# Adapter with gathered rows (4 transfers, 8 narrow products, one stacked product) and scores as three products of high and low parts

## Chip, core and metric

One core of one Trainium2 chip. The metric is the device time of one execution in microseconds (us); lower is better.

## What is computed

Four layers are added to x (64 batch elements of 64 tokens of 512 features), one after the other. Layers 1 and 3 matter here.

```
x  = x + L0(x)                                   # a 64x64 matrix per element, picked by a number
# L1: attention over a paged cache, 257 blocks of 16, window 256
q, k, v = x Wq, x Wk, x Wv;  q, k: rms norm, rope
k, v go into the cache;  scores = q k^T * SCALE, masked to the window
x  = x + softmax(scores) v Wo
x  = x + (x W2[id] + b2[id])                     # L2: an expert per element
# L3: a dense layer and an adapter of rank 16 per element
x  = x + x W3^T + ((x A[idx]^T) B[idx]^T) * s[idx]   # 8 adapters
```

## The kernel before

All tensors are f32. Stage one (`pa`, to about 290 us) computes L0, q, k and v for 32 pairs of batch elements (128 token rows) and writes x1, turned queries and new keys and values to DRAM. It also loads the late weights (Wo, W3, A, B) and splits each into a high part (type fp32r) and a low part, so that a product of two split operands is three fast products: high x high, high x low, low x high (`exact_products`, L87 to L94).

Stage two (`pb`) is a loop over pairs, unrolled by two, with a queue written out by hand for each engine. In the body for pair p an engine works on three pairs at once: attention for p, the output product, x2 and the expert for q = p - 1, and x3 and layer 3 for r = p - 2. Semaphores tie the engines together.

Attention of a pair is 4 calls of `scores(pr, j)` (j is batch element b = j // 2 and head group gp = j % 2), each with two products on halves of the rows (64 rows each) into banks 0 and 1: `QB` (queries) by `KT` (turned keys), both f32, 336 columns (SPAN). An f32 product is issued as two instructions, an fp32r product as one. DVE's `masked(pr, u)` adds the mask FM and takes the maximum, ACT's `exp` follows, DVE's `norm` divides, PE's `turn` transposes, ACT's `probs` copies to PT, PE's `values` multiplies with the values, ACT's and DVE's `heads` make the high and low parts OTH and OTL. PE's `keys` transposes the keys of one j into bank 4, and ACT's `keys` copies them to KT.

Layer 3 for r: PE's `turn_x(XB3)` transposes x3 into bank 7. ACT copies it to XTH3 (high part, L1258), DVE subtracts to get XTL3 (low part, L1344). `dense3_high` (L1522) needs XTH3 only, `adapter` (L1484) needs both and multiplies with all 8 adapters' A at once: 4 x 3 products of 128 columns, giving 128 rows = 8 adapters x rank 16. DVE's L1353 multiplies by `adapt` (a mask with the scaling, zero for all adapters but the element's own), L1358 and L1301 split the result to XAH and XAL. `dense3_low` (L1528) and `adapted_sum` (L1489, 3 products of 512 columns with B) end the sum in bank 6, and DVE's `out_sum` adds x3.

The order of PE's body: scores(0), turn_x(XB3), turn 6 and 7 of q, keys, dense3_high, adapter, values(3) of q, scores(1), turn 0 and 1, keys, dense3_low, adapted_sum, output of q, values(0), scores(2), turn_x(XB2), turn 2 and 3, keys, half of expert, values(1), scores(3), turn 4 and 5, keys of the next pair, the other half of expert, values(2). Expert, values and adapter of the new kernel work on halves of the columns (64 each).

SP issues the transfers of a body in this order: queries and masks of the next pair, W2 of one element (1 MB), the output's store, x1, bias rows, W2 of the other element. POOL issues 12 indirect transfers for the pages of keys and values.

Of the kernel before, what the change touches and what calls it, by code (L numbers as in the profile page):

```python
# [10 lines left out]
F32 = mybir.dt.float32  # L11
# [9 lines left out]
P = 128  # L21
# [75 lines left out]
def build(nc, t, out):  # L97
    ctx = ExitStack()
    with ctx:
# [13 lines left out]
        tabw_d = nc.dram_tensor("tabw_scratch", [NB, WSLOTS], F32).ap()  # L113

# [15 lines left out]
        adapt = sb("adapt", [P, NB])  # L130
# [5 lines left out]
        NWL = KC * D * 2 + KC * P + D  # L136
        wlh = sb("wlh", [P, NWL], F32R)
        wll = sb("wll", [P, NWL], F32R)

        def late(tile, which):  # L140

            a, n = {"wo": (0, D), "w3": (KC * D, D), "a": (2 * KC * D, P), "b": (2 * KC * D + KC * P, D)}[which]
            k = 1 if which == "b" else KC
            return tile[:, a:a + k * n].rearrange("p (k n) -> p k n", k=k)
# [25 lines left out]
        s_wl = sem("late_split")  # L170
        s_xth = sem("x1t_high")
# [32 lines left out]
        with pa:  # L204
# [4 lines left out]
            wlr = sa("wlr", [P, NWL])  # L209
# [71 lines left out]
            phys = flat[:, 0:SPAN].rearrange("p (m u) -> p m u", u=BLOCK)  # L281
            none, some = (trig[0:CH, 3 + i, :, :].rearrange("p b c -> p (b c)")[:, 0:NCH * NB] for i in range(2))
            ew, twb = wlr[0:NB, 0:NW], wlr[0:NB, NW:2 * NW]
            trb = wlr[0:NB, 2 * NW:2 * NW + NB * SLOTS].rearrange("p (b s) -> p b s", s=SLOTS)
            adi = sa("adi", [P, NB], I32)
            adf = sa("adf", [P, NB])
# [5 lines left out]
            N_SMALL = 6  # L292
# [36 lines left out]
            def _(dve):  # L329
# [53 lines left out]
                def indices():  # L383
# [96 lines left out]
                    step(v.tensor_scalar(pns[:, :], pni[:, :], 4, None, ALU.arith_shift_right))  # L480
# [3 lines left out]
                    step(v.tensor_copy(adf[:, :], adi[:, :]))  # L484
                    yield
                    step(v.tensor_scalar(adapt[:, :], adf[:, :], pnf[:, 0:1], scal[:, 0:1], ALU.is_equal, ALU.mult))
# [134 lines left out]
                def late_low(i):  # L621
                    def run():
                        dve.wait_ge(s_wlh, i + 1)
                        part = slice(i * 1024, (i + 1) * 1024)
                        split(wlh[:, part], wll[:, part], wlr[:, part]).then_inc(s_wl, 1)
                    return run

# [7 lines left out]
                between.update({21: go_on(1), 23: go_on(2), 26: go_on(4)})  # L635
                between.update({27: late_low(0), 28: late_low(1), 29: late_low(2),
                                31: in_turn(late_low(3), late_low(4))})
# [4 lines left out]
            def _(sp):  # L642
# [18 lines left out]
                for dst, src in (  # L661
# [4 lines left out]
                    (adi[:, :], t["ad"].partition_broadcast(P)),  # L666
# [3 lines left out]
                sp.dma_start(eid[:, :], t["id"].rearrange("(o b) -> o b", o=1)).then_inc(s_wlate, 16)  # L670
                blocks(1)
# [43 lines left out]
                def late_weights(*loads):  # L715
                    def run():
                        sp.wait_ge(s_lw, 3)
                        for dst, src in loads:
                            sp.dma_start(dst, src).then_inc(s_wlate, 16)
                    return run  # L720

                sp.wait_ge(s_const, N_CONST)
                bodies(sp, body, {
                    12: tables_out,
# [3 lines left out]
                    25: late_weights((late(wlr, "a"), t["aT"].rearrange("(k p) n -> p k n", p=P)),  # L728
                                     (late(wlr, "b")[:, 0, :], t["bT"]))})
                store_qt(PAIRS - 1)  # L730
                sp.wait_ge(s_x1o, 16 * PAIRS)
# [97 lines left out]
            def _(act):  # L829
# [22 lines left out]
                def late_high(i):  # L852
                    def run():
                        act.wait_ge(s_wlate, 16 * 5)
                        part = slice(i * 1024, (i + 1) * 1024)
                        copy(wlh[:, part], wlr[:, part]).then_inc(s_wlh, 1)
                    return run

# [24 lines left out]
                def body(p):  # L883
# [17 lines left out]
                    if has_pair(p):  # L901
# [6 lines left out]
                       {26: in_turn(late_high(0), late_high(1))} | {p: late_high(p - 25) for p in (27, 28, 29)})  # L908
# [105 lines left out]
        with pb:  # L1014
# [9 lines left out]
            KT = [sbt(f"KT{i}", [P, GP, SPAN]) for i in range(2)]  # L1024
# [20 lines left out]
            XAM = sbt("XAM", [P, 2, T])  # L1045
            XAH = sbt("XAH", [P, P], F32R)
            XAL = sbt("XAL", [P, P], F32R)
# [10 lines left out]
            s_kt = sem("kt_ready")  # L1058
# [21 lines left out]
            s_xt3 = sem("x3t_ready")  # L1080
            s_xa = sem("xa_done")
# [81 lines left out]
            def _(sp):  # L1163
# [20 lines left out]
                def body(pr, attention, dense, adapted):  # L1184
# [21 lines left out]

                    if isinstance(p, int) and p == 0:
# [440 lines left out]
```

## Time and profile before

| | |
|---|---|
| median of 3 runs | 1105.84 us (1093.63 to 1112.4) |
| the profiled execution | 1100.0 us |
| its span, first to last instruction | 1098.2 us |
| mean granted TensorE clock | 0.975 |
| PE / DVE / ACT / POOL busy | 92% / 60% / 49% / 49% of the span |
| DMA | 196.16 MB, mean 179 GB/s |

Engines: PE is the matrix engine (PEld its weight loads), DVE the vector engine, ACT the scalar engine, POOL and SP issue transfers. A row of a timeline has start and length in us, engine, line, operation, output<-inputs, shape and count; in brackets stands the idle time before it and what ended it. A row of a stretch has its length and then, for each engine, busy us (instructions).

### The profile page before, as it was taken

How to read it: one execution, taken by the hardware profiler on the slowest of the kernel's cores; microseconds unless marked ns; L12 is line 12 of the kernel's file. 1: busy time of each engine (PE TensorE's matmuls, PEld its weight loads, DVE VectorE, ACT ScalarE, POOL GpSimd, SP SyncE). 2: the span in 40 equal slices, each digit the busy share in tenths (PEclk: the TensorE clock that was granted, in tenths of full speed). 3: DMA queues.
4: the chain of work that ended last, by engine and by line, in shares of the span. 5: the costliest groups of instructions: out<-in, count | busy, mean ns of one | idle time of the engine just before them, and what ended most of it. 6: DMA issues, size and time to landing. Idle time of an engine off the chain costs nothing.

```text
span 1098.2 us, 24011 instructions
## 1 busy us (share of the span) xinstructions
PE 1010.2 (92%) x6438; PEld 717.1 (65%) x6438; DVE 657.6 (60%) x1928; ACT 542.2 (49%) x1337; POOL 542.1 (49%) x597
## 2 busy tenths in 40 slices
PE   7998999999469999899999898999999999999998
PEld 6676777677346666666666666666666666666666
DVE  5899897667435555555555465555555565555553
ACT  4347776575344454454444454545444544444451
POOL 3554544358555455454555455445554645554500
PEclk9999999999679999999999999999999999999999
DMA  4343443455356676566666666566666657665641
GB/s 134 114 152 119 150 143 119 154 189 164 125 177 189 189 232 209 171 196 214 203 190 204 191 208 200 180 223 193 199 215 205 200 181 230 192 197 179 203 145 67
DMA packets 95337, 196.16 MB, mean 179 GB/s; under 512 B 31346, under 2 KB 40114, under 8 KB 87110
## 3 DMA queue, kind: packets, MB, share of 16 engines
q1 hardware_dynamic: 63942, 149.49, 42.0%
q0 software_dynamic: 30784, 44.16, 14.4%
q10 hardware_dynamic: 576, 2.10, 0.5%
q8 instruction: 15, 0.25, 0.1%
q14 instruction: 20, 0.16, 0.0%
HBM read 195.08 MB, written 33.56 MB: 208 GB/s over the span
## 4 chain that ended last, share of the span: by engine, by line
PE 57%; another core or an unknown queue 6%; DVE 4%; issue 3%; ACT 3%; DVEq 0%; ACTq 0%
PE bank L93 13%; PE bank L1476 8%; PE bank L1438 8%; PE bank L1451 7%; PE bank L1430 6%; PE bank L1526 5%; PE bank L1406 4%; PE bank L1417 3%; PE bank L1530 2%; ACT PR L1240 1%; DVE SM L1307 1%; DVE XB L1329 1%; DVE PR L1318 0%; DVE XBB L1382 0%
## 5 line engine op out<-in xcount | busy, mean ns | idle before, releaser
L1307 DVE CUSTOM_DVE_ANT_0 SM<-bank,FM 128x336 f32<-128x336 f32 x256 | 129.8, 507 | 80.0 <-PE bank L1430 34.1
L1240 ACT ACTIVATE PR<-SM,nb 128x336 f32<-128x336 f32 x256 | 146.8, 581 | 18.3 <-issue 13.8
L1132 POOL DMA_INDIRECT KVE<-in_pool,idxs_e x90 | 93.4, 1037 | 120.0 <-PE bank L1451 100.7
L1132 POOL DMA_INDIRECT KV<-in_pool,idxs x96 | 98.8, 1030 | 100.5 <-PE bank L1451 79.2
L1231 ACT ACTIVATE PT<-bank 112x384 f32<-112x384 f32 x256 | 112.8, 488 | 66.8 <-PE bank L1438 34.9
L1476 PE MATMUL bank<-W,XT 128*64 128x512 f32 x512 | 126.0, 614 | 12.7 <-ACT XT L1231 12.7
L1142 POOL DMA_INDIRECT KVE<-kv_scratch,idxs_e x93 | 93.1, 1001 | 78.1 <-DMA KVE<-in_pool,idxs_e 49.9
L1142 POOL DMA_INDIRECT KV<-kv_scratch,idxs x96 | 96.2, 1002 | 61.6 <-issue 32.6
L1438 PE MATMUL bank<-ident,PR 128*112 128x128 f32 x768 | 112.1, 284 | 7.1 <-DVE PR L1318 5.2
L93 PE MATMUL bank<-wqh,XTH 128*128 128x512 f32 x256 | 106.2, 415 | 9.3 <-DVE XTL L500 6.8
L1430 PE MATMUL bank<-KT,QB 64*128 64x336 f32 x512 | 109.6, 506 | 4.9 <-issue 2.2
L1438 PEld LDWEIGHTS bank<-ident,PR 128*112 128x112 f32 x768 | 85.1, 136 | 41.9 <-DVE PR L1318 21.5
L93 PE MATMUL bank<-wqh,XTL 128*128 128x512 f32 x256 | 101.6, 397 | 0.0
L93 PE MATMUL bank<-wql,XTH 128*128 128x512 f32 x256 | 101.2, 395 | 0.0
L1231 ACT ACTIVATE XT<-bank 128x512 f32<-128x512 f32 x32 | 19.1, 597 | 159.9 <-PE bank L1406 147.9
L1318 DVE TENSOR_SCALAR PR<-PR,rinv 128x336 f32<-128x336 f32 x256 | 91.3, 399 | 4.5
L780 POOL TENSOR_TENSOR RT<-RT,SW 128x384 f32<-128x384 f32 x31 | 31.4, 1013 | 121.0 <-DVE SW L509 121.0
L1315 DVE RECIPROCAL rinv<-rs 128x2 f32<-128x2 f32 x128 | 20.7, 162 | 104.1 <-ACT PR L1240 101.3
L1476 PEld LDWEIGHTS bank<-W,XT 128*64 128x64 f32 x512 | 31.7, 138 | 61.3 <-issue 48.8
L1231 ACT ACTIVATE OTH<-bank 128x256 fp32r<-128x256 f32 x64 | 24.4, 381 | 94.8 <-PE bank L1451 92.8
L1301 DVE TENSOR_TENSOR OTL<-bank,OTH 128x256 fp32r<-128x256 f32 x64 | 27.1, 424 | 68.3 <-ACT OTH L1231 66.3
L1451 PEld LDWEIGHTS bank<-PT,KVE 112*64 112x64 f32 x768 | 44.4, 139 | 35.2 <-issue 21.5
(201 smaller groups left out, 2234.8 us busy)
## 6 DMA issues: line engine op xcount, KB each, us to landing
W<-in_w SPq DMA_DIRECT2D x64, 1024.0 KB
FM<-mask SPq DMA_DIRECT2D x64, 168.0 KB
X<-in_x SPq DMA_DIRECT2D x32, 256.0 KB
x_scratch<-X SPq DMA_DIRECT2D x32, 256.0 KB, 2.0
qt_scratch<-QT SPq DMA_DIRECT2D x32, 256.0 KB
QB<-qt_scratch SPq DMA_DIRECT2D x32, 256.0 KB
XB<-x_scratch SPq DMA_DIRECT2D x32, 256.0 KB
BB<-in_b SPq DMA_DIRECT2D x64, 128.0 KB
```

The lines of the kernel that those rows point to most:

```text
L93: last = mm(out, l, r, start=start and i == 0, stop=stop and i == len(todo) - 1)
L1132: pool.indirect_dma_start(out=KV[k][:, c, :], out_offset=None, in_=t["pool"], in_offset=bass.IndirectOffsetOnAxis(ap=idxs[k][:, c:c + 1], ...
L1142: pool.indirect_dma_start(out=KV[k][:, c, :], out_offset=None, in_=kv_d, in_offset=bass.IndirectOffsetOnAxis(ap=idxs[k][:, NCH + c:NCH + c ...
L1231: return nc.scalar.activation(dst, src, ACT.Copy)
L1240: nc.scalar.activation(PR[u % 2][:, :], SM[u % 2][:, :], ACT.Exp, bias=nb[:, u:u + 1], scale=SCALE, accum_out=rs[:, u:u + 1]).then_inc(s_e, 1)
L1307: v.tensor_tensor_reduce(out=SM[u % 2][:, :], in0=bank[u % 2][:, 0:SPAN], in1=FM[k][:, :], scale=1.0, scalar=-3e38, op0=ALU.add, op1=ALU.m ...
L1318: v.tensor_scalar(PR[g2][:, :], PR[g2][:, :], rinv[:, 2 * j + g2:2 * j + g2 + 1], None, ALU.mult).then_inc(s_pn, 1)
L1430: mm(bank[g2][:, 0:SPAN], QB[pr.par][rows, b, 2 * gp:2 * gp + 2, :].rearrange("p c t -> p (c t)"), KT[b][rows, gp, :], start=True, stop=Tr ...
L1438: last = nc.tensor.transpose(bank[2 + u % 2][0:CH, c * P:(c + 1) * P], PR[u % 2][:, c * CH:(c + 1) * CH], ident[:, :])
L1451: last = mm(bank[5][g2 * HD:(g2 + 1) * HD, gp * P:(gp + 1) * P], KV[2 * pr.par + b][:, c, (G + g) * HD:(G + g + 1) * HD], PT[g2][:, c, :], ...
L1476: last = mm(bank[6][half * T:(half + 1) * T, :], XT2[:, k, half, :], W2[pr.par][half][:, k * D:(k + 1) * D], start=(k == 0), stop=(k == KC ...
L1526: mm(bank[6][:, :], XTH3[:, k, :], w[:, k, :], start=k == 0 and w is w3_h, stop=False)
```

## The change

Scores: KT and QB are split into high and low parts (KTH, KTL, QBH, QBL, fp32r). ACT's copies write the high parts (`keys`, and a new `queries_high`), DVE has new subtractions `keys_low` (4 a body) and `queries_low` (1 a body), and a call of scores has three products per half.

Adapter: A is laid out by adapter, each 16 rows four times, in SBUF (AS); B is scaled and split in stage one and stored in DRAM as high, high, low, low. SP gets four more transfers a body: A of each element's adapter (AG, 128 KB each) and B (BG, 128 KB each). `adapter` is 4 x 2 products f32 of 64 columns, on XT3, an exact copy of the turned x3. ACT now writes XT3, and XTH3 is a cast of DVE. `sel` (by row group) makes XA, whose rows hold high and low parts in turn, so that one fp32r product with BG has all four terms. The output product is cut in two around it.

```diff
@@ SP
+                    def adapter_columns(q):
+                        numbers = [sp.value_load(aid[0:1, bass.ds(q * 2 + b, 1)], min_val=0, max_val=NA - 1)
+                                   for b in range(2)]
+                        wait(sp, s_xa, q)
+                        for b, e in enumerate(numbers):
+                            sp.dma_start(AG[:, b, :], AS[:, :, :, :].rearrange("p (e k) s r -> p e (k s r)", e=NA)
+                                         [:, bass.ds(e, 1)].rearrange("p o c -> p (o c)")).then_inc(s_ag, 16)
+                        wait(sp, s_l3, q)
+                        for b, e in enumerate(numbers):
+                            sp.dma_start(BG[b * T:(b + 1) * T, :].bitcast(F32), bs_d[bass.ds(e, 1)]
+                                         .rearrange("o g r n -> (o g r) n")).then_inc(s_bg, 16)
...
                     if adapted:
                         store(p - 2)
+                    if dense:
+                        adapter_columns(p - 1)
@@ ACT
-                    copy(KT[b][:, gp, :], bank[4][:, 0:SPAN]).then_inc(s_kt, 1)
+                    copy(KTH[b][:, gp, :], bank[4][:, 0:SPAN]).then_inc(s_kt, 1)
+
+                def queries_high(pr):
+                    act.wait_ge(s_qin[pr.par], at(pr.i, 16, 15))
+                    wait(act, s_s, 8 * (pr.n - 1))
+                    copy(QBH[pr.par][:, :, :, :], QB[pr.par][:, :, :, :]).then_inc(s_qh, 1)
...
-                        copy(XTH3[:, :, :].rearrange("p k t -> p (k t)"), bank[7][:, :]).then_inc(s_xt3h, 1)
+                        copy(XT3[:, :, :].rearrange("p k t -> p (k t)"), bank[7][:, :]).then_inc(s_xt3f, 1)
...
                         heads(p, 0)
+                        if not last_pair(pr):
+                            queries_high(pr.move(1))
@@ DVE
+                def keys_low(pr, b, gp):
+                    dve.wait_ge(s_kt, at(pr.n, 4, 2 * b + gp))
+                    low(KTL[b][:, gp, :], bank[4][:, 0:SPAN], KTH[b][:, gp, :]).then_inc(s_ktl, 1)
...
                     if adapted:
+                        dve.wait_ge(s_xt3f, at(r, 1, 0))
+                        wait(dve, s_l3, r)
+                        v.tensor_copy(XTH3[:, :, :], XT3[:, :, :]).then_inc(s_xt3h, 1)
                         dve.wait_ge(s_xt3h, at(r, 1, 0))
...
+                        keys_low(pr, 0, 1)
                         norm(p, 0)
...
+                        xa = bank[1 if last_dense(p) else 7][:, 0:T]
+                        v.tensor_copy(XAH[:, :], xa).then_inc(s_xah, 1)
+                        v.tensor_scalar(XAM[:, :], xa, sel[:, 1:2], None, ALU.mult).then_inc(s_xam, 1)
...
+                        for b in range(2):
+                            rows = slice(b * T, (b + 1) * T)
+                            v.scalar_tensor_tensor(XA[rows, rows], XAH[rows, :].bitcast(F32), sel[rows, 0:1],
+                                                   XAM[rows, :], ALU.mult, ALU.add).then_inc(s_xal, 1)
@@ PE
+                    products = ((QBH, KTH), (QBH, KTL), (QBL, KTH))
+                    for i, (queries, turned) in enumerate(products):
+                        for g2 in range(2):
+                            rows = slice(g2 * HD, (g2 + 1) * HD)
+                            last = mm(bank[g2][:, 0:SPAN],
+                                      queries[pr.par][rows, b, 2 * gp:2 * gp + 2, :].rearrange("p c t -> p (c t)"),
+                                      turned[b][rows, gp, :], start=i == 0, stop=i == 2)
...
+                    for k in range(KC):
+                        for b in range(2):
+                            rows = slice(b * T, (b + 1) * T)
+                            last = mm(bank[of][rows, 0:T], AG[:, b, k * T:(k + 1) * T], XT3[:, k, rows],
+                                      start=k == 0, stop=k == KC - 1, skip_group_check=True)
...
+                    mm(bank[of][:, :], XA[:, :], BG[:, :], start=False, stop=True).then_inc(s_l3, 1)
```

The order on DVE at the start of a body, ahead of the low part of x3 (SM is a masked score tile, XTH and XTL are the parts of the turned x3, PR the probabilities). Before:

```order
L1307 ISA SM,mx<-bank,FM 128x336
L1307 ISA mx 128x1
L1311 TENSOR_SCALAR nb<-mx 128x1
L1343 REGISTER_ALU
L1301 TENSOR_TENSOR XTL<-bank,XTH 128x512
L1315 RECIPROCAL rinv<-rs 128x2
```

Now:

```order
L1375 ISA SM,mx<-bank,FM 128x336
L1375 ISA mx 128x1
L1379 TENSOR_SCALAR nb<-mx 128x1
L1414 REGISTER_ALU
L76 REGISTER_ALU
L1416 CAST XTH<-XT 128x512
L1361 TENSOR_TENSOR XTL<-XT,XTH 128x512
L1364 ISA
L1361 TENSOR_TENSOR KTL<-bank,KTH 128x336
L1383 RECIPROCAL rinv<-rs 128x2
```

The cast to XTH3 has come in behind the masked scores, and a key subtraction ahead of the normalising.

The order on DVE in the last third of a body, from the head subtraction OTL on (QBL is the low part of the next pair's queries). Now:

```order
L1361 TENSOR_TENSOR OTL<-bank,OTH 128x4x64
L1368 REGISTER_ALU
L1361 TENSOR_TENSOR QBL<-QB,QBH 128x512
L1460 ISA
L1462 TENSOR_TENSOR XBB<-XB,BB 128x512
...
L1364 ISA
L1361 TENSOR_TENSOR KTL<-bank,KTH 128x336
L1397 TENSOR_TENSOR XB<-bank,XBB 128x512
L1383 RECIPROCAL rinv<-rs 128x2
L1386 TENSOR_SCALAR PR<-PR,rinv 128x336 x2
```

Between XBB and the key subtraction stand masked(6) and masked(7), as before; the query subtraction ahead of them and the key subtraction ahead of x3 (L1397) are new.

## Rows read from the trace of the kernel before

**Rows 1.** Stretch 400 to 1000: busy us (instructions) by engine, TensorE clock, DMA share, GB/s.

```profile
400.00:1000.00 600.00, 563.78 (x3997) 391.40 (x3997) 329.38 (x1132) 282.11 (x787) 309.94 (x344) 0.99 0.65 199
```

**Rows 2.** Timeline of PE, one body: start us, us, instruction.

```profile
758.41 0.84 PE L1430 MATMUL bank<-KT,QB 64*128 64x336 f32 x4
...
760.54 0.48 PE L1526 MATMUL bank<-wlh,XTH 128*128 128x512 f32 x1
...
762.47 0.22 PE L93 MATMUL bank<-XTH,wlh 128*128 128x128 f32 x1
...
763.85 0.88 PE L1451 MATMUL bank<-PT,KVE 112*64 112x128 f32 x12
...
767.37 0.40 PE L93 MATMUL bank<-wlh,XAH 128*128 128x512 f32 x1
...
768.06 0.39 PE L93 MATMUL bank<-wlh,OTH 128*128 128x512 f32 x1
...
776.58 0.55 PE L1430 MATMUL bank<-KT,QB 64*128 64x336 f32 x2
...
780.95 0.83 PE L1430 MATMUL bank<-KT,QB 64*128 64x336 f32 x4
```

**Rows 3.** Timeline of PE: first scores of pairs 4 and 30.

```profile
390.81 0.83 PE L1430 MATMUL bank<-KT,QB 64*128 64x336 f32 x3
...
1024.56 0.55 PE L1430 MATMUL bank<-KT,QB 64*128 64x336 f32 x2
```

**Rows 4.** PE's waits, 340 to 1060: total us, times, longest.

```profile
PE bank L1406 <- DVE XB L1329: 13.8, 11, 2.2
PE bank L1476 <- ACT XT L1231: 12.7, 13, 2.0
```

**Rows 5.** Timeline 699.9 to 702.3: POOL issues, ACT and DVE start late.

```profile
699.95 0.98 POOL L1142 DMA_INDIRECT KV<-kv_scratch,idxs  x1 [0.41 <-issue]
...
700.02 0.66 PE L1406 MATMUL bank<-ident,XB 128*128 128x128 f32 x4
...
702.10 0.60 ACT L1231 ACTIVATE XT<-bank 128x512 f32<-128x512 f32 x1 [5.85 <-PE bank L1406]
702.16 0.51 DVE L1307 CUSTOM_DVE_ANT_0 SM<-bank,FM 128x336 f32<-128x336 f32 x1 [2.38 <-remote]
```

**Rows 6.** A wait of PE, and the stretch 456 to 460 behind it.

```profile
455.90 0.66 PE L1406 MATMUL bank<-ident,XB 128*128 128x128 f32 x4 [2.49 <-DVE XB L1371]
...
456.00:460.00 4.00, 4.00 (x19) 2.62 (x21) 1.09 (x6) 3.14 (x8) 0.00 (x0) 0.57 0.70 262
```

**Rows 7.** One call of scores: PEld's loads; PE's next instruction.

```profile
705.35 0.30 PEld L1430 LDWEIGHTS bank<-KT,QB 64*128 64x128 f32 x4 [0.17 <-issue]
...
706.12 0.32 PE L1438 MATMUL bank<-ident,PR 128*112 128x128 f32 x1
```

**Rows 8.** Timeline of DVE around the same body's start and end.

```profile
757.94 0.69 DVE L1329 TENSOR_TENSOR XB<-bank,XBB 128x512 f32<-128x512 f32 x1 [0.84 <-PE bank L1476]
758.55 0.15 DVE L1315 RECIPROCAL rinv<-rs 128x2 f32<-128x2 f32 x1
...
759.43 0.51 DVE L1307 CUSTOM_DVE_ANT_0 SM<-bank,FM 128x336 f32<-128x336 f32 x1
...
760.94 0.68 DVE L1301 TENSOR_TENSOR XTL<-bank,XTH 128x512 fp32r<-128x512 f32 x1
...
778.08 0.68 DVE L1382 TENSOR_TENSOR XBB<-XB,BB 128x512 f32<-128x512 f32 x1
778.68 0.50 DVE L1307 CUSTOM_DVE_ANT_0 SM<-bank,FM 128x336 f32<-128x336 f32 x1
```

**Rows 9.** Timeline of ACT: the copy of the first element's heads.

```profile
705.49 0.38 ACT L1231 ACTIVATE OTH<-bank 128x256 fp32r<-128x256 f32 x1 [0.59 <-PE bank L1451]
```

**Rows 10.** Groups of DVE by form: xcount | busy us, mean ns | idle before.

```profile
L1311 DVE TENSOR_SCALAR nb<-mx 128x1 f32<-128x1 f32 x256 | 39.4, 154 | 8.9
...
L1358 DVE CAST XAH<-XAM 128x128 fp32r<-128x128 f32 x32 | 7.3, 227 | 1.1
```

More of the change, by code:

```diff
@@ L281, in build @@
             phys = flat[:, 0:SPAN].rearrange("p (m u) -> p m u", u=BLOCK)
+            BSH, BSL = (trig[:, :, :, :].rearrange("p a b c -> p (a b c)")[:, i * D:(i + 1) * D].bitcast(F32R)
+                        for i in range(2))
             none, some = (trig[0:CH, 3 + i, :, :].rearrange("p b c -> p (b c)")[:, 0:NCH * NB] for i in range(2))
@@ L720, in late_weights, with store_b @@
                     return run
+                def store_b():
+                    sp.wait_ge(s_wl, 3)
+                    for g in range(4):
+                        sp.dma_start(bs_d[:, g], (BSH, BSL)[g // 2].bitcast(F32)).then_inc(s_bso, 16)
                 sp.wait_ge(s_const, N_CONST)
                 bodies(sp, body, {
+                    30: store_b,
                     12: tables_out,
@@ L1389, in body @@
                         masked(pr, 7)
+                    if attention and not last_pair(pr):
+                        keys_low(pr.move(1), 0, 0)
                     if dense:
@@ L1424, in scores @@
                     if j == 0:
-                        pe.wait_ge(s_qin[pr.par], at(pr.i, 16, 15))
-                    pe.wait_ge(s_kt, at(p, 4, j))
+                        pe.wait_ge(s_ql, at(p, 1, 0))
+                    pe.wait_ge(s_ktl, at(p, 4, j))
                     wait(pe, s_mx, p * 8 + 2 * j)
-                    for g2 in range(2):
-                        rows = slice(g2 * HD, (g2 + 1) * HD)
-                        mm(bank[g2][:, 0:SPAN],
-                           QB[pr.par][rows, b, 2 * gp:2 * gp + 2, :].rearrange("p c t -> p (c t)"),
-                           KT[b][rows, gp, :], start=True, stop=True).then_inc(s_s, 1)
+                    products = ((QBH, KTH), (QBH, KTL), (QBL, KTH))
[5 more added lines that the diff above has]
+                                      turned[b][rows, gp, :], start=i == 0, stop=i == 2)
+                            if i == 2:
+                                last.then_inc(s_s, 1)
                 def turn(p, u):
@@ L1561, in body @@
                     if adapted:
-                        dense3_low()
+                        dense3_low(r)
+                    if dense:
+                        if adapted:
+                            pe.wait_ge(s_xah, at(r, 1, 0))
+                            pe.wait_ge(s_xam, at(r, 1, 0))
+                        output(q, 0, 2)
+                    if adapted:
                         adapted_sum(r, 6)
                     if dense:
-                        if adapted:
-                            pe.wait_ge(s_xam, at(r, 1, 0))
-                        output(q, 0, KC)
+                        output(q, 2, KC)
                     if attention:
```

123 lines of the change are left out of this document (78 added, 45 removed).

## Prediction

> **What bounds the kernel now.** I read first the stretch from 400 to 1000 us [rows 1]: 600 us of the second stage in steady state, where PE is busy for 563.8 us (94%) at a granted clock of 0.99, DVE for 329 (55%), ACT for 282 (47%) and the DMA engines for 65%. PE is the bound. Next the timeline of PE over one body (one pair of batch elements) in which nothing went wrong: from the first scores at 758.41 to those of the next pair at 780.95 it took 22.54 us, with no wait [rows 2]. Then the same distance over many bodies: pair 4 begins at 390.81 and pair 30 at 1024.56, 26 bodies in 633.75 us, 24.38 each [rows 3]. So 1.84 us of a mean body, some 53 us over the 29 bodies of this kind, is no work of PE. PE's waits name the largest parts, 13.8 us in 11 waits for x3 (DVE) and 12.7 us in 13 waits for the turned x2 (ACT) [rows 4]. The timeline of one of these shows what they are: four transposes end at 700.68, POOL has issued an indirect transfer at 699.95, and both ACT and DVE, which wait for different things, start only at 702.10 and 702.16 [rows 5]. DVE's wait is put down to an unknown queue ("remote"). Two engines freeze together for about 1.4 us beside a DMA issue; I call this a freeze. Its cause isn't shown.
>
> **PE's work in the change.** Each call of scores now goes from one f32 product to three fp32r products per half of the rows. Before, the call takes 0.77 us to the next instruction (705.35 to 706.12), with four weight loads within its first 0.30 us [rows 7]. An fp32r product of 512 columns takes (762.47 - 760.54) / 8 = 0.24 us here [rows 2], so one of 336 some 0.16. An f32 one of the same shape is issued as two instructions, and 4 loads and 4 matmuls on two halves of the rows that run side by side make the 0.77. If the halves still run side by side, three steps of 0.16 replace what was two of some 0.28 (half of 0.77 less a first load and a change of shape): 0.48 for 0.56, and with shorter pieces between them I take 0.65 for 0.77, a gain of 0.12. If they don't, it is six steps, 0.96 + 0.2 = 1.15, a loss of 0.38. No fp32r product on half the rows is in the trace, so both ends stay; I take the first, since the f32 ones do it.
>
> The adapter goes from 12 fp32r products to 8 f32 ones on 64 columns, 16 instructions. Before: 763.85 - 762.47 = 1.38 us [rows 2]. The value products, also f32 on halves of the columns, are the nearest: 12 instructions of 128 columns in 0.81, 0.068 each. Sixteen of half that length lie between 16 x 0.034 = 0.54 and 16 x 0.068 = 1.08; I take 0.60, near the shape that is streamed: gain 0.78. The product with B goes from 3 of 512 columns (768.06 - 767.37 = 0.69 us [rows 2]) to one, 0.22: gain 0.47. Over a body PE loses 4 x 0.12 + 0.78 + 0.47 = 1.73 us of 22.54.
>
> The Trainium skill ("TensorE: Matmul & The Clock Gate", Part 3, what overlaps and what doesn't) says that a weight load overlaps a running matmul only where the row group differs, which speaks against three short products on the same rows: each would wait for its own load. By that rule a call costs 3 x (0.11 + 0.14) + 0.1 = 0.85 us, an estimate from the page's load time of columns / 1.2. The trace is against it: all four loads of a call are over within 0.30 us [rows 7], while its matmuls take 0.84 us [rows 2].
>
> **What is late next.** The gain counts only if PE stays the bound. The change puts work on DVE exactly where PE waits. The high part of the turned x3, which was ACT's copy, is now a DVE cast that stands behind masked(0) and masked(1). Before, PE reached the first product that reads XTH3 2.13 us after the first scores (760.54), and DVE got past both masked steps at 760.94, that is later [rows 2, 8]. With the cast there, PE must wait. And before masked(6) and masked(7) stands the subtraction for the queries, behind them one for keys, then x3, which PE needs for its turn. The chain of the new kernel, from step starts where one instruction follows another:
> - From the end of values(1) on PE (the start of scores(3)): ACT's head copy starts 0.14 later (705.49 against 705.35) [rows 7, 9], takes a step of 0.33, then the query copy of 512 columns and its signal 0.65: 1.12.
> - DVE: query subtraction 0.61 (a step like 757.94 to 758.55), XBB 0.60 (778.08 to 778.68), masked(6) and (7) 1.51 (759.43 to 760.94), key subtraction of 336 columns 0.43 (the masked step of the same size takes 0.51 in full, and a step is 0.08 less than the full time, as 0.61 for 0.69), x3 0.61, the last normalising 0.88 (758.55 to 759.43), masked(0) and (1) 1.51 [rows 8]: 6.15.
> - The cast. A copy of 128 columns takes 227 ns and a one-column instruction of one source 154 [rows 10], 0.57 ns a column, so 512 take 0.45, and 0.05 for the signal: 0.50. Its bounds are 0.23 and the 0.69 of a subtraction of the same size.
>
> Together 1.12 + 6.15 + 0.50 = 7.77 us in which PE's own work (scores(3) to the keys of the next body) is shorter and doesn't count. The rest of the circle is PE from the first XTH3 product to the end of values(1): 776.58 - 760.54 = 16.04 [rows 2], less the adapter 0.78, B 0.47 and two calls of scores 0.24, which is 14.55. The circle is 22.32 us, against 22.54: it gains 0.22 us a body where PE's sum alone gains 1.73. The 1.5 us difference will be PE waiting, most of it ahead of the first XTH3 product.
>
> The speed of the cast is a place for the Trainium skill ("VectorE: DVE Perf Modes", the perf-mode tier table): one-source f32 work from SBUF to SBUF goes at twice the rate, two-source work doesn't. The 0.57 ns a column of the one-source row agrees; a subtraction of 512, two sources, takes 0.68 [rows 8]. At the single rate the cast would take some 0.2 us more, and the circle 22.5, no gain at all.
>
> **Other edits.** The key subtractions ahead of scores(1), (2) and (3) are covered: PE turns these keys a whole stage of products before it reads them (dense3_high and the adapter, dense3_low and the output, the expert's half). I cost them at nothing, and at 0.43 each where that cover is gone. The adapter's own DVE steps are four for three, all smaller: nothing. Stage one loses half a split (4 parts and one of 512 columns for 5) and gets a broadcast copy of 2048 elements on ACT and a store of 1 MB: 1 us. SP issues 4 more transfers a body, 0.5 MB; at 199 GB/s [rows 1] a body of 24.38 us moves 4.85 MB now, so 10% more. The two of A are asked for behind the output's store, about half a body before their use, and PE never waits for a weight tile now, so the bytes cost nothing directly. But freezes come beside DMA issues: 10% more of 53 us is 5 us. It could be 0, or 10 if they go with the number of issues (on SP and POOL 21 a body, 25 after).
>
> **The sum.** The circle holds for some 29 bodies: 29 x -0.22 = -6.4. Stage one +1, freezes +5: about 0. The profiled execution took 1100.0 us (span 1098.2 and 1.8 around it), 5.8 below the median of the three runs. I predict **1100 us**, half a per cent below that median, where about 2% (22 us) is what a measurement can tell from no change.
>
> **Rivals.**
> - PE stays the bound and the cast is hidden: then -1.73 x 29 = -50, with +6 for the rest 1056 us. For it speaks that PE is at 94%; against it that DVE was past masked(1) only 0.40 us after PE had begun on XTH3, before anything was added.
> - The halves of the rows don't run side by side in fp32r. Two calls lie on the circle: 22.32 + 2 x 0.50 = 23.32, or +0.78 a body over before: 1100 + 23 + 6 = 1129 us.
> - Loads that don't overlap. Four loads on two halves take 0.30 us, 0.15 for each step [rows 7]; if the second and third product each wait for their load, a call costs 0.30 more than I take and the circle 0.60: 22.92 us a body, 0.38 over before, 1100 + 11 + 6 = 1117 us. That all four loads are over long before the last matmul speaks against it. It is the mechanism of the skill's rule on loads named above.
> - Slower: the clock. After a wait of 2.49 us ending at 455.90 the stretch from 456 to 460 has a granted clock of 0.57, near the lower of the two levels (1.2 of 2.4 GHz) [rows 6]; that is 4 x 0.43 = 1.7 us lost. The new kernel waits about 1.2 us ahead of the XTH3 products in every body, right behind the place where x3's freezes (11 of them) already stop PE. If such a stretch comes in 25 of 29 bodies, with all of the wait and more freezes, it is +43: 1143 us. It decides from 17 bodies on (1128 us). Against it: a granted clock of 0.99 over 600 us leaves room for some five such stretches now (9 us lost at most) [rows 1], and 1.2 us is shorter than the wait shown.
>
> **Chances.** Forecast 0.50 (own range 1080 to 1118); PE-bound 0.16; no side by side 0.10; loads 0.07; clock 0.10; the rest, freezes that double, 0.07. The case of a PE-bound body and the low end of the forecast (an adapter of 0.54, a score of 0.6 us, no more freezes) give faster by over 2% (below 1084) 0.23. Slower (above 1128) is the clock, half of no side by side and half of the freezes: 0.19. Within 2%: 0.58. The range goes from the PE-bound case to the row case: 1058 to 1132.
>
> **What would show it.** Right: the first XTH3 product waits about 1.2 us for DVE's cast in nearly every body; PE's share in the steady part falls to some 90%; an undisturbed body takes 22.3 us; a call of scores takes 0.65, the adapter 0.60, the product with B 0.22. Wrong: no such wait, or bodies of 21 us; a scores call over 1 us; a granted clock below 0.95 in the steady part; a wait for the gathered A or B.

## Result and the profile after

The changed kernel takes 1137.5 us (median of 10 executions, 1119.8 to 1150.0) against 1099.4 us for the kernel before (10 executions, 1090.2 to 1112.4): ratio 1.029, 95% interval 1.0225 to 1.0362. The ratios, here and below, leave out executions that are over 1.5% above the fastest of the same kernel, and the medians keep them. The forecast was 1100, no change, with a range from 1058 to 1132. It is slower, and outside the range.

The page of the changed kernel (its profiled execution took 1138.3 us), busy time of each engine and the DMA total:

```profile
span 1136.5 us, 25742 instructions
PE 980.6 (86%) x6758; PEld 703.3 (62%) x6758; DVE 751.0 (66%) x2155; ACT 561.9 (49%) x1370; POOL 537.4 (47%) x597
DMA packets 109694, 213.99 MB, mean 188 GB/s; under 512 B 33284, under 2 KB 49732, under 8 KB 101464
```

The steady part, which answers to [rows 1], and PE's waits in it, which answer to [rows 4]:

```profile
400.00:1000.00 600.00, 513.44 (x4043) 362.18 (x4042) 379.00 (x1236) 279.37 (x768) 290.99 (x328) 0.97 0.72 210
```

```profile
PE bank L1619 <- DVE XTH L1416: 30.1, 21, 4.3
PE bank L1489 <- DVE XB L1397: 13.8, 11, 2.6
PE bank L1515 <- issue: 11.8, 18, 2.8
PE bank L1489 <- DVE XB L1448: 10.5, 11, 1.8
PE bank L1563 <- ACT XT L1283: 8.9, 7, 2.7
```

PE fell from 94% to 86% (513.4 of 600 us), and DVE rose by 50 us. The largest wait is the predicted one, for the cast XTH; but its longest is 4.3 us where 1.2 was expected, and the old waits for x3 (XB) and the turned x2 (XT) are still there. In stage one PE works as before, 266.1 us of the first 290 us for 265.0, but the first scores start at 296.54 us for 293.80, 2.7 us later.

Now PE over one body of the changed kernel in which nothing went wrong (pair 27; [rows 2] is the like of before). Lines are left out:

```profile
989.04 0.42 PE L1515 MATMUL bank<-KTH,QBH 64*128 64x336 f32 x2 [0.21 <-issue]
989.29 0.32 PE L1515 MATMUL bank<-KTL,QBH 64*128 64x336 f32 x2
989.45 0.32 PE L1515 MATMUL bank<-KTH,QBL 64*128 64x336 f32 x2
989.70 0.65 PE L1489 MATMUL bank<-ident,XB 128*128 128x128 f32 x4
...
992.22 0.50 PE L1619 MATMUL bank<-wlh,XTH 128*128 128x512 f32 x1 [0.92 <-issue]
...
994.26 0.69 PE L1577 MATMUL bank<-XT,AG 128*64 128x64 f32 x16
994.78 0.83 PE L1538 MATMUL bank<-PT,KVE 112*64 112x128 f32 x12
...
999.52 0.40 PE L1584 MATMUL bank<-BG,XA 128*128 128x512 f32 x1
999.75 0.39 PE L93 MATMUL bank<-wlh,OTH 128*128 128x512 f32 x1
...
1006.77 0.42 PE L1515 MATMUL bank<-KTH,QBH 64*128 64x336 f32 x2
...
1011.28 0.42 PE L1515 MATMUL bank<-KTH,QBH 64*128 64x336 f32 x2 [0.18 <-issue]
```

From scores to scores 22.24 us (predicted 22.32). The three products of a call of scores take 989.70 - 989.04 = 0.66 us (0.65), the adapter 994.78 - 994.26 = 0.52 (0.60), the product with B 0.23 (0.22), the wait ahead of the first XTH product 0.92 (1.2). PE's part of the circle, from the first XTH product to scores(3), takes 1006.77 - 992.22 = 14.55 us (14.55). DVE at the same place:

```profile
991.65 0.15 DVE L1379 TENSOR_SCALAR nb<-mx 128x1 f32<-128x1 f32 x1
991.74 0.43 DVE L1416 CAST XTH<-XT 128x512 fp32r<-128x512 f32 x1
992.20 0.69 DVE L1361 TENSOR_TENSOR XTL<-XT,XTH 128x512 fp32r<-128x512 f32 x1
```

The cast takes 0.43 us (0.45). So every price of work was right within 0.1 us. The mean body isn't such a body: pair 4 starts at 394.48 and pair 30 at 1066.38, 671.90 / 26 = 25.84 us against 24.38 [rows 3], which is 1.46 x 29 = 42 us over the 29 bodies. Between these two pairs alone the changed kernel loses 671.90 - 633.75 = 38.2 us, all of the 38.3 by which the two profiled spans differ. What was predicted wrong lies between the clean body and the mean one: that part went from 1.84 us a body to 25.84 - 22.24 = 3.60, in the freezes.

### The profile page after: what moved, and what is told of

Read it like the earlier page. It is cut to its first block and busy times, and to the rows that moved or that the text cites. A ratio compares the mean times of both kernels' runs of the same rounds, so it can differ in the third digit from the quotient of the medians.

```text
span 1136.5 us, 25742 instructions
## 1 busy us (share of the span) xinstructions
PE 980.6 (86%) x6758; PEld 703.3 (62%) x6758; DVE 751.0 (66%) x2155; ACT 561.9 (49%) x1370; POOL 537.4 (47%) x597
## 5 line engine op out<-in xcount | busy, mean ns | idle before, releaser
L1170 POOL DMA_INDIRECT KV<-in_pool,idxs x96 | 95.5, 995 | 110.7 <-PE bank L1538 81.0
L1283 ACT ACTIVATE XT<-bank 128x512 f32<-128x512 f32 x64 | 38.2, 598 | 213.1 <-PE bank L1489 181.4
L1170 POOL DMA_INDIRECT KVE<-in_pool,idxs_e x90 | 89.7, 997 | 108.4 <-PE bank L1538 82.8
L1283 ACT ACTIVATE PT<-bank 112x384 f32<-112x384 f32 x256 | 112.6, 489 | 30.8 <-PE bank L1525 22.2
L1619 PE MATMUL bank<-wlh,XTH 128*128 128x512 f32 x124 | 57.4, 463 | 39.9 <-DVE XTH L1416 37.0
L1361 DVE TENSOR_TENSOR KTL<-bank,KTH 128x336 fp32r<-128x336 f32 x128 | 64.4, 503 | 32.7 <-ACT KTH L1283 25.7
L1515 PE MATMUL bank<-KTH,QBH 64*128 64x336 f32 x256 | 54.8, 424 | 23.5 <-issue 15.0
L1489 PE MATMUL bank<-ident,XB 128*128 128x128 f32 x256 | 42.3, 288 | 37.2 <-DVE XB L1397 17.7
```

The lines of the kernel that those rows point to most:

```text
L1170: pool.indirect_dma_start(out=KV[k][:, c, :], out_offset=None, in_=t["pool"], in_offset=bass.IndirectOffsetOnAxis(ap=idxs[k][:, c:c + 1], ...
L1283: return nc.scalar.activation(dst, src, ACT.Copy)
L1361: return v.tensor_tensor(dst, exact, high.bitcast(F32), ALU.subtract)
L1515: last = mm(bank[g2][:, 0:SPAN], queries[pr.par][rows, b, 2 * gp:2 * gp + 2, :].rearrange("p c t -> p (c t)"), turned[b][rows, gp, :], sta ...
L1619: mm(bank[6][:, :], XTH3[:, k, :], w[:, k, :], start=k == 0 and w is w3_h, stop=False)
```

## The experiments

All on the same chip as a run of the kernel before, whose own median goes from 1097 to 1115 us between chips. The ratio is what to compare, with its 95% interval. Where all of the pages' transfers are out, executions of a kernel differ by 0.2% at most, and by 0.8% at most with six of the twelve. There the microseconds are compared, since the ratio mostly says how slow the kernel before is on that chip: before_no_pages and before_held_only ran on different chips, and a body takes 22.54 us in both.

| label | what differs | us | ratio to before |
|---|---|---|---|
| after | the change | 1137.5 | 1.029 (1.0225 to 1.0362) |
| scores_only | before + scores part | 1147.9 | 1.030 (1.025 to 1.034) |
| adapter_only | before + adapter part | 1117.5 | 1.016 (1.009 to 1.023) |
| xth_act | change, XTH3 by ACT | 1114.5 | 0.997 (0.992 to 1.001) |
| adapter_xth_act | adapter part, XTH3 by ACT | 1107.0 | 1.011 (1.003 to 1.018) |
| no_gather | change without the 4 transfers | 1184.6 | 1.060 (1.050 to 1.070) |
| before_dma | before + 4 such transfers | 1119.8 | 1.005 (1.001 to 1.009) |
| before_no_pages | before, no indirect transfers | 1040.1 | 0.947 (0.941 to 0.953) |
| after_no_pages | change, none | 1034.8 | 0.942 (0.937 to 0.948) |
| scores_no_pages | scores_only, none | 1034.5 | 0.933 (0.927 to 0.939) |
| adapter_xth_no_pages | adapter_xth_act, none | 1000.2 | 0.902 (0.896 to 0.908) |
| before_held_only | before, 6 of 12 indirect | 1043.9 | 0.941 (0.937 to 0.945) |
| after_held_only | change, 6 of 12 | 1098.5 | 0.990 (0.982 to 0.997) |
| before_held_later2 | the same 6, a quarter body later | 1041.4 | |
| after_held_later2 | the same 6, a quarter body later | 1058.5 | |
| before_pages_later2 | all 12 a quarter body later | 1192.1 | 1.077 (1.067 to 1.088) |
| after_pages_later2 | the same | 1206.8 | 1.091 (1.082 to 1.101) |
| after_pages_later4 | half a body later | 1383.5 | 1.248 (1.238 to 1.257) |
| adapter_xth_later2 | a quarter body later | 1164.5 | 1.040 (1.030 to 1.051) |

**The parts of the change.** scores_only and adapter_only are after.py with the other part's edits undone. xth_act is:

```diff
@@ ACT
+                        copy(XTH3[:, :, :].rearrange("p k t -> p (k t)"), bank[7][:, :]).then_inc(s_xt3h, 1)
                         copy(XT3[:, :, :].rearrange("p k t -> p (k t)"), bank[7][:, :]).then_inc(s_xt3f, 1)
@@ DVE
-                        wait(dve, s_l3, r)
-                        v.tensor_copy(XTH3[:, :, :], XT3[:, :, :]).then_inc(s_xt3h, 1)
```

> ACT writes the high part XTH3 straight from bank 7 again, and then XT3; the DVE cast is gone, all else as in the changed kernel. Theory 1 (the circle through DVE has no slack, so that every freeze of ACT or DVE is paid in full): PE no longer waits about 1.2 us ahead of the first XTH3 product, an undisturbed body falls from 22.3 to about 21.0 us, and freezes are partly absorbed again: 1137 - 29 x 1.3 - 10 to 15, about 1085 us. Theory 2 (the four added transfers a body bring more freezes): the wait goes too, but the lost 3.5 us a body of freezes stay: about 1100 us.

Measured 0.997. Theory 1 asks for 1085 / 1105 = 0.982, theory 2 for 0.995; by the number it is the second, which before_dma below takes away. PE's wait for XTH is gone but for 1.7 us on ACT, its wait for x3 (13.6 us in 13 waits) stays. Past the first two pairs no body came near theory 1's 21.0 us; the shortest takes 22.09. The cast on DVE is worth 1.029 - 0.997, some 36 us: more than 29 times its own 0.5 us (14).

> The kernel before with the scores change alone (high and low parts of keys and queries, three products per half); layer 3 as before, XTH3 by ACT, XTL3 by DVE. PE's sum falls by 4 x 0.11 to 22.1 us a body. Theory 1: the circle through DVE now ends at x3, about as long as PE's own work from the end of values(1) (4.9 against 5.1 us), so nothing is gained in a clean body and freezes are paid more often: 1095 to 1110 us. Theory 2: 29 x -0.4, about 1088 us.

> The adapter part alone (gathered rows, narrow products, the XTH3 cast on DVE), scores as before. The circle through DVE loses the query subtraction, one key subtraction, the query copy (0.61 + 0.43 + 0.65) and gains 0.24 on PE: 22.3 - 1.5 = 20.9 us, less than PE's own 21.3 us. Theory 1 (freezes cost what the slack doesn't cover): better than before, 1085 to 1100 where before is 1105. Theory 2 (the transfers): +10 and more above before. The wait ahead of the first XTH3 product stays at 0.8 us or more.

Each part alone is slower than before, scores by 3.0%, the adapter by 1.6%; they don't add up to the 2.9% of both. PE has less work in both. The theory of the slack had both near before or better (1095 to 1110, and 1085 to 1100, for a before of 1105) and missed both. A sum of edits doesn't describe this kernel; something is lost that no edit owns.

> The adapter part alone, with XTH3 written by ACT as before. PE has no regular wait: 22.5 - 1.25 = 21.3 us a clean body, 29 x -1.25 = -36 us less what the freezes take back; 1075 to 1085 where before is 1105. If the time comes out as before, the freezes take back all that PE gains, whatever the slack.

The adapter part with the cast taken off DVE's chain: still 1.011 where 0.973 to 0.982 was expected, though by its sum both ACT and DVE have slack.

**Bytes and number of transfers.** no_gather issues A's and B's transfers for the first pair only; before_dma gives the kernel before four transfers of the same size and kind a body.

```diff
@@ SP, no_gather
-                    if dense:
+                    if dense and isinstance(p, int) and p == 1:
                         adapter_columns(p - 1)
@@ SP, before_dma
+                    if dense:
+                        more(p - 1)
```

> The changed kernel with the four transfers of A and B made for the first pair only (all pairs use the adapter rows of pair 0, so the values of layer 3 are not the reference's); no other edit. Theory 1 (no slack): transfers matter little, 1125 to 1137 us. Theory 2 (more freezes by the transfers): the mean body loses up to 1.7 us, 1137 - 50, about 1087 us, and DVE's waits for an unknown queue fall.

> The kernel before, plus four transfers a body of the same sizes, at the same place of SP's queue, with the same two loads of numbers, into tiles that nobody reads; no engine waits for them. Theory 1 (no slack): within 10 us of before, 1099 to 1109. Theory 2 (more freezes by the transfers): 40 to 50 us above before, about 1145 us.

before_dma is 0.5% slower (0.1 to 0.9%), some 5 us, the size of the very term that the prediction had. no_gather is 6% slower than before, slower than the change with its transfers, and misses both theories. It also takes out SP's waits and loads of numbers for these transfers, so the rest of SP's queue can run earlier. So neither the bytes nor the number of transfers on SP explains the loss; fewer of them made it worse. That kernel's DVE waited 80.5 us in 52 waits from 400 to 1000 us for nothing that has a name ("remote"), against 50.3 in 31 in the changed kernel.

How long engines are frozen doesn't decide alone either. From 400 to 1000 us, ACT and DVE together have 68.0 us of "remote" waits in 33 in before, 94.3 in 43 in the changed kernel, and 119.9 in 48 in before_dma. PE is idle for 36 us in before and 43 in before_dma, but 87 in the changed kernel, of which the regular wait for the cast (1.15 us a body, below) is some 27. before_dma hides more freezes than the changed kernel has. These are single traces, and they scatter.

**Without the pages.** POOL's 12 indirect transfers of a body are left out from pair 2 on (the waits for them are set to what is already there):

```diff
@@ POOL
-                    if not attention:
+                    if not attention or not isinstance(pr.n, int) or pr.n > 1:
                         return
```

> The kernel before with POOL's indirect transfers of the attention loop made for the first two pairs only; later pairs read the keys and values of those (their attention is not the reference's). Nothing else moves. If the freezes come with POOL's indirect transfers, every body takes the undisturbed 22.5 us: 29 x 1.8 = 53 us less, about 1050 us. If they come with SP's transfers or with anything else, less than 15 us is gained.

> The changed kernel with the same part left out. If the freezes come with POOL's indirect transfers and the clean circle is as I worked it out (22.3 us a body), the order of the two kernels turns round: some 29 x 0.25 = 7 us below the kernel before without pages, about 1043 us. If the changed kernel is slow for a cause of its own (a longer circle), it stays 25 to 35 us above it.

The stretch 400 to 900 us of before_no_pages, then of after_no_pages, then PE's waits in the latter:

```profile
400.00:900.00 500.00, 500.00 (x3619) 351.74 (x3616) 297.61 (x1023) 252.10 (x711) 0.00 (x0) 1.00 0.47 154
```

```profile
400.00:900.00 500.00, 470.70 (x3850) 336.30 (x3848) 362.61 (x1186) 267.89 (x738) 0.00 (x0) 1.00 0.54 178
```

```profile
PE bank L1619 <- DVE XTH L1416: 25.4, 22, 1.5
```

Before is PE-bound without a gap: all 500 us busy, every body from pair 2 on 22.53 to 22.56 us. The changed kernel alternates between 22.2 and 22.7 (403.16 to 941.88 us for 24 bodies, 22.45 each), with one wait about 1.15 us long in each body, for the cast. That is the prediction's circle, 22.32, and 0.13 more. And without pages the changed kernel is 5.3 us **faster** (1034.75 against 1040.06), where 7 was expected. The pages cost the kernel before 1096.9 - 1040.1 = 57 us (1096.9 is its time on that chip), the changed one 1.0293 x 1096.9 - 1034.8 = 94 us (87 to 102 by the interval of the ratio). The difference of the two, 37, less the 5.3 is the 32 us by which the change lost. That holds by the way it is worked out; what the runs add is that the loss is there only with the pages' transfers.

> The adapter part alone with XTH3 by ACT, and no indirect transfers from pair 2 on. PE is the bound of a clean body: 22.54 - 0.86 - 0.46 = 21.2 us, 29 x -1.3 = -38: 1002 us, 0.914 of before. If it comes near 1035 instead, the clean body isn't PE's, and the narrow products gain nothing even without freezes.

> The scores change alone, without indirect transfers from pair 2 on. PE's sum falls by 4 x 0.11: 22.1 us a body, 1028 us, if the circle through DVE is not longer than PE's; by my steps the two are near each other, so up to 1040. In neither case 1070 or more, which is what the 33 us that the scores change cost with transfers would need if it were a cost of its own.

The first confirms PE's prices of the adapter: bodies of 21.27 us with PE busy for 500 of 500, and 1000.2 us where 1002 was expected. scores_no_pages has bodies of 22.3 us, between PE's sum of 22.1 and the old 22.54, and 1034.5 us lies in its expected 1028 to 1040. With 1.0106 x 1096.9 = 1108.6 us for adapter_xth_act, the pages cost that kernel some 108 us, against 57 in before.

**Half of the pages.** In the held_only kernels POOL issues only the 6 transfers of old rows in a body (three for each element); those of new rows are left out.

> The kernel before with 6 instead of 12 indirect transfers a body: those that fetch the new rows of keys and values are left out from pair 2 on (attention misses the new tokens). If the freezes go with the number of POOL's indirect transfers, half of the 57 us that leaving all out gained: 5.2% / 2 = 2.6% below before. If only the large transfers from the pool matter, under 1% below.

> The changed kernel with the same 6 transfers left out. Leaving all 12 out gained 8.4% (1.029 to 0.942 of before). By the number of transfers: half of it, 0.985 of before. If the changed kernel is paid back more than half as soon as POOL has free time between its transfers: 0.97 or lower.

In before six issues cost 4 us (1043.9 against 1040.1), in the changed kernel 64 (1098.5 against 1034.8). The share by number, half of the 57, missed the first of them; the second, 0.990, lies by its expected 0.985. So the number of issues isn't the price. after_held_only is so regular that one body shows it. Its timeline around x3 (POOL, SP's queue, DVE and PE; lines between left out):

```profile
630.49 1.01 POOL L1171 DMA_INDIRECT KV<-in_pool,idxs  x1 [8.20 <-PE bank L1545]
...
631.21 1.94 PE L1570 MATMUL bank<-W,XT 128*64 128x512 f32 x8
...
631.80 0.99 POOL L1171 DMA_INDIRECT KV<-in_pool,idxs  x1 [0.30 <-issue]
...
633.09 0.99 POOL L1171 DMA_INDIRECT KV<-in_pool,idxs  x1 [0.30 <-issue]
...
633.28 0.51 DVE L1364 TENSOR_TENSOR KTL<-bank,KTH 128x336 fp32r<-128x336 f32 x1
633.33 1.51 SPq L1246 DMA_DIRECT2D BB<-in_b  x2
...
635.00 0.69 DVE L1400 TENSOR_TENSOR XB<-bank,XBB 128x512 f32<-128x512 f32 x1 [1.21 <-remote]
...
635.75 0.66 PE L1492 MATMUL bank<-ident,XB 128*128 128x128 f32 x4 [1.09 <-DVE XB L1400]
```

POOL waits for PE's values(1) and then issues three times. DVE, done with KTL at 633.79, has all that it needs for x3 (PE's expert products ended at 633.15) and starts it 1.21 us later, 0.92 us after POOL's last issue ended; PE then waits 1.09. The same in 23 bodies of the 600 us, which hold some 24: 30.8 us of DVE, and 28.0 us of PE waiting for x3. PE also waits 15.0 us for x2 there, and for neither in after_no_pages. Over 29 bodies the two make some 51 of the 64 us.

In before_held_only the freeze at x3 isn't hidden, it doesn't occur: DVE's waits for x3 are put down to PE's product (22.6 us in 27 waits, the longest 0.9), none to "remote". One such place:

```profile
654.54 0.99 POOL L1133 DMA_INDIRECT KV<-in_pool,idxs  x1 [0.30 <-issue]
...
655.68 0.69 DVE L1332 TENSOR_TENSOR XB<-bank,XBB 128x512 f32<-128x512 f32 x1 [0.83 <-PE bank L1483]
...
655.84 0.99 POOL L1133 DMA_INDIRECT KV<-in_pool,idxs  x1 [0.30 <-issue]
```

PE's product ends at 655.56, between two issues (655.53 and 655.84), and DVE starts at once; in after_held_only it ended at 633.15, inside an issue. Whether that is what decides isn't shown.

**The issues moved.** This tells place from number: nothing is changed but the count of PE's values for which POOL waits (two more is one call later, about a quarter of a body).

```diff
                     def used(b):
-                        return 8 * (p - 2) + 4 * (b + 1)
+                        return 8 * (p - 2) + 4 * (b + 1) + 2
```

> The changed kernel with only the six issues of held rows (as in after_held_only, 1098.5 us, where DVE's x3 freezes once in every body, right behind the issue that values(1) lets go), and these issues one call of `values` later, about 5.5 us. No new rows are loaded, so no later chain of POOL is in the way. Theory of the place: the issue no longer falls on DVE's chain to the XTH3 cast; the freeze at x3 goes, and so do most of the 64 us that these issues cost: 1070 us or less. If the new place hits another wait of PE (PT of ACT), up to 1100. Rival, same cost everywhere in a kernel with a short PE body: 1092 to 1105, with the waits at the same rows. If pages are late even so, PE waits in values for more than 1 us a body.

> The kernel before with only the issues of held rows (1043.9 us, where they cost 4), one call of `values` later. Theory of the place: the cost changes; from 1040 (still hidden) up to 1090 if they fall on a wait without slack. Rival, the 22.5 us body of PE hides six issues wherever they fall: 1040 to 1048. Late pages: over 1090, with PE waiting in values.

after_held_later2 takes 1058.5 us, 40 less than with the same six issues a quarter body earlier, and inside the 1070 that was expected of the place; before_held_later2 keeps the 1041 that PE's bound gives it, which the rival had expected as well. 24 us of the pages' cost are left in the changed kernel. All freezes of DVE at x3 are gone. What is left falls on ACT's copies of PT and KTH (two groups of the waits of after_held_later2, 400 to 1000 us):

```profile
ACT PT L1286 <- remote: 36.9, 23, 2.5
ACT KTH L1286 <- remote: 6.6, 19, 1.0
```

With all twelve issues moved the same way:

> The kernel before, pages one call of `values` later. Theory of the place: moves by more than 10 us from before, in either direction (57 us of pages' cost to lose, at best 1040). Rival, same cost everywhere: within 5 us of before.

> The changed kernel whole, but POOL asks for a body's pages one call of `values` later (used(b) + 2 in its wait on PE, about 5.5 us), nothing else. Theory (what the pages cost depends on which waits of PE their issues hit): the cost of the pages, some 100 us in the changed kernel against 57 in before, moves by more than 10 us, and the engine and place of the `remote` waits move with it. If DVE's chain from the query subtraction to the XTH3 cast comes free of issues, 1095 us or less. Rival (each issue costs the same wherever it falls, and the shorter PE body just hides less): within 10 us of 1137. Rival 2 (POOL is itself the bound, since it has only 1 to 4 us of waiting for PE left in a body): slower by 30 us or more, with PE waiting for pages.

> The same with two calls of `values` (used(b) + 4, about 11 us, half a body; the two halves of a body's issues change places in PE's order). Theory of the place: since held(1) now falls where held(0) fell, the 12 issues lie at nearly the same places as in the changed kernel, so a time near 1137, unless pages come late (1150 and up). Rival, POOL bound: slower than one call later.

> Adapter part alone with XTH3 written by ACT (1107 us, 1.011 of before; 1000 without pages), and the pages one call of `values` later. Theory of the place: the 107 us that the pages cost here moves by more than 10 us; if the new place lies in the slack that ACT and DVE have, 1060 us or less, faster than both kernels. Rival, same cost everywhere: 1097 to 1117.

All got worse, before by 7.7%, half a body later 25%. The cost moves by more than 10 us, as the theory of the place has it, but 1095, near 1137 and 1060 or less were hoped for in the three variants of the change and came out at 1207, 1384 and 1165. The order of the times is that of the rival by which POOL is the bound and pages come late. Its sign is missing: in none of the four traces does PE wait for a page (350 to 1100 us). From PE's wait for PT in values (61.5 us in 26 waits in before_pages_later2) I first took the pages to be late. The rows of ACT say otherwise. ACT's costliest wait in that kernel, then ACT, POOL and PE at one such place:

```profile
ACT OTH L1231 <- remote: 167.7, 36, 5.7
```

```profile
716.01 0.22 ACT L1240 ACTIVATION_READ_ACCUMULATOR PR<-SM,nb 128x1 f32 x1
721.76 0.38 ACT L1231 ACTIVATE OTH<-bank 128x256 fp32r<-128x256 f32 x1 [5.53 <-remote]
722.04 0.86 ACT L1231 ACTIVATE PT<-bank 112x384 f32<-112x384 f32 x2
```

```profile
717.07 1.01 POOL L1142 DMA_INDIRECT KVE<-kv_scratch,idxs_e  x1 [0.16 <-issue]
718.42 0.99 POOL L1142 DMA_INDIRECT KVE<-kv_scratch,idxs_e  x1 [0.35 <-issue]
719.72 0.99 POOL L1142 DMA_INDIRECT KVE<-kv_scratch,idxs_e  x1 [0.31 <-issue]
```

```profile
716.03 0.83 PE L1451 MATMUL bank<-PT,KV 112*64 112x128 f32 x12
...
723.03 0.66 PE L1451 MATMUL bank<-PT,KV 112*64 112x128 f32 x8 [2.46 <-ACT PT L1231]
```

ACT needs the values that PE finished by 716.9, and starts at 721.76, again 1.05 us after the last of POOL's issues. It stood still for 4.9 us with its input there, through all of them, and PE ran dry behind it. Moving the issues moved the freeze in the kernel before from DVE's x3 and masked scores (42 us) to ACT's head copy (168 us). In the changed kernel the head copy's went from 34.2 us to 168.9 (in 39 waits), from adapter_xth_act to adapter_xth_later2 from 52.5 to 171.8 (in 35). In after_pages_later4 it sits on the turned x2 (ACT, 117.9 us) and on the masked scores (DVE, 111.8), and A's and W2's transfers come late too (PE waits 43.9 us for them). In these runs the place of the issues decides what the pages cost, and the waits that they meet move with it.

## Why the prediction was wrong, step by step

- **PE's prices**: right. Scores 0.66 us for 0.65, adapter 0.52 for 0.60, B 0.23 for 0.22. The halves run side by side (starts at 989.04, 989.29, 989.45), which refutes that rival (1.15 us a call), and the weight loads overlap, for a call takes 0.66 us with them: the rule of the Trainium skill ("TensorE: Matmul & The Clock Gate", Part 3) that a load overlaps a matmul only of another row group would have given 0.85 us a call, and the trace decides against it.
- **What is late next**: right. The circle through DVE bounds the clean body, 22.45 us in the mean without pages for 22.32, with a wait of 1.15 us for the cast for the 1.2 predicted. PE-bound bodies (1056 us) are refuted. The cast took 0.43 us for the 0.45 worked out, beside 0.69 for the two-source subtraction of the same size, so one-source f32 work does go at the double rate of the Trainium skill's tier table ("VectorE: DVE Perf Modes") also where it writes fp32r.
- **-6.4 for the circle, +1 for stage one**: together -5.4; measured without pages -5.3 us, and that near is luck. The first scores start 1.3 us later (294.21 for 292.93), as priced. The body gains 22.54 - 22.45 = 0.10 us and not 0.22, 2.6 us from pair 4 to pair 30 (586.13 and 583.51 us). The rest, some 4 us, is gained ahead of pair 4 and behind the start of pair 30, where the prediction had nothing.
- **The clock**: not the mechanism. 0.97 against 0.99 in the steady part, and 1.00 in both kernels without pages; [rows 6] shows it low behind a long wait of PE. The 2% are at most 12 us of the 600 and weren't tried apart, so the freezes' price below may hold a share of the clock.
- **The failed step**: "10% more of 53 us is 5 us". It priced the freezes by the bytes on the queues, +5 us. Added bytes do cost that (before_dma, some 5 us), but what the pages' transfers cost rose from 57 to 94 us, +37. That they are the source is shown by the kernels without them. Why they cost more is in part argued: ACT and DVE freeze for longer in the changed kernel (94.3 us for 68.0 in the 600), and less of it is hidden (before_dma hides 119.9 us), since the change took the slack from the engines that freeze; the runs don't divide the 37 between the two. The prediction held both facts, eleven x3 freezes in [rows 4] and a circle through x3 without slack, and did not multiply them. Its last rival, freezes that double, was the right one, at 0.07; doubling would have been +53, and +37 came.

Not settled: what physically stops ACT, DVE and SP; whether it is POOL's issuing or the traffic of the transfers, since every run that drops or moves one drops or moves the other. (In after_held_only such transfers land a median of 3.7 us after their issue, later than the freeze ends in the rows above, so it isn't a wait for the data itself.) Open, too, is why x3 is caught in after_held_only and not in before_held_only, why no_gather got worse, and why adapter_xth_act, whose DVE and ACT aren't on a circle, pays some 108 us (moving its issues made it 1.040, so place matters there too, but no run showed a good place). No complete version here beats the kernel before; xth_act equals it.

## What to carry to other kernels

A kernel whose bound engine hides stalls of the others can get less from a change than its sum says, and here lost: work put on the others takes away cover. Multiply each recurring stall seen in the trace by whether its wait lies on the new critical circle. Where "remote" waits stand beside POOL's indirect transfers, time the kernel once without those transfers: it gives the clean body. Here the rest hung on where POOL issues them; look there before trimming work.

## What the runs showed of the hardware

- In four traces (before, the changed kernel, before_pages_later2, after_held_only), from 400 to 1000 us, ACT and DVE have 127 waits of 0.5 us or more put down to "remote". In 123 of them POOL is issuing an indirect transfer, and 113 end 0.5 to 1.35 us after the end of the issue before. POOL issues for 12 x 1.3 us of a body, so the first number alone says little; the second lies far above chance, for only 20 to 40% of all moments of these traces are that far behind an issue. In 23 waits the next issue is already running at the end, so the run of issues needn't be over. Other traces are less clear: 37 of 63 such waits end so in no_gather, 12 of 25 in after_held_later2. Without the indirect transfers ACT and DVE have no "remote" wait in this stretch at all. An engine that misses its release until about 1 us after an issue is the reading of this, not a thing seen.
- SP is slowed too: its two transfers for BB take 1.14 to 1.19 us in 26 of 27 bodies of after_no_pages (400 to 1000 us), and 1.50 to 2.49 in 22 of 24 of after_held_only.
- The same kernel without these transfers takes 5.3% less time and repeats within 0.1% (1039.6 to 1040.2) instead of 1.3% (1090.2 to 1104.5, on the same chip).
- Three fp32r products of 336 columns on half the rows, two halves side by side, took 0.66 us with their loads, in steps of 0.25, 0.16 and 0.25; the f32 product of the same data 0.77.
